# One core GNN and expert layer: counting edges in groups of 4 destinations, with the comparisons made eight chunks at once

### What does this kernel compute?

```python
...
    msg_sum = jax.ops.segment_sum(x[src], dst, num_segments=n)
    deg = jax.ops.segment_sum(jnp.ones((src.shape[0],), x.dtype), dst, num_segments=n)
    agg = msg_sum / jnp.maximum(deg, 1.0)[:, None]
    f = agg @ W_l.T + b_l + x @ W_r.T
    f = jax.nn.gelu(f, approximate=False)
...
    return f + x                    # after a layer norm of f
...
x = x + gnn(layernorm(x), edges)
x = x + experts(layernorm(x))       # top-1 routing, capacity 977, relu, two matmuls
```

### What does the change do?

Counting uses groups of 4 destinations (196 keys, GD = 4) and 28 tiles (T = 28) in place of 8 destinations (392 keys) and 24 tiles. This gives 2052 chunks in place of 1508, 28 x 32 = 896 code loads in place of 384, and 422 gathers in place of 518. Two groups share a PSUM bank and are copied out together. VectorE makes the one-hot rows of a batch of eight chunks by two `tensor_tensor` comparisons in place of sixteen `tensor_scalar` ones, with a fourth buffer of batches. Each tile's codes have a semaphore of their own. The search for the first edge of each group has 8 rounds in place of 4, and its results stay spread over the partitions. The order of SyncE's program behind the code loads, and the place of `general()`, are as before.

```diff
-T = 24
-GD = 8
+T = 28
+GD = 4
 TG = P // GD
 GW = GD * NT
 NG = T * TG
-KEY_UNIT = 1.0 / GD
+PAIR = 2
+PG = TG // PAIR
+KEY_UNIT = 1.0 / 8
...
-HOT_BATCHES = 3
+HOT_BATCHES = 4
...
-    chunk, source, gathered, pace, lag = 0.20, 0.23, 0.24, 5.1, 2
+    chunk, source, gathered, pace, lag = 0.12, 0.23, 0.24, 6.0, 2
...
+            sp.wait_ge(starts_found, 2)
+            sp.dma_start(start_table.rearrange("(p r) -> p r", p=P), starts[:, 0, :]).then_inc(starts_stored, 16)
+            sp.dma_start(load_table.rearrange("(p r) -> p r", p=P), starts[:, 1, :]).then_inc(loads_stored, 16)
+            sp.wait_ge(loads_stored, 16)
+            sp.dma_start(start_row, load_table[0:NCAP].rearrange("(a c) -> a c", a=1)).then_inc(starts_ready, 16)
             sp.wait_ge(starts_stored, 16)
-            sp.dma_start(start_row, start_table.rearrange("(a c) -> a c", a=1)).then_inc(starts_in, 16)
-
-            start = [sp.alloc_register(f"sp_start{q}") for q in range(TG)]
-
-            def count_codes(t, k):
-                sp.load(start, start_row[0:1, t * TG:(t + 1) * TG])
+            sp.dma_start(next_start[0:P - 1, :], start_table[1:1 + (P - 1) * ROUNDS].rearrange("(p r) -> p r", p=P - 1)
+                         ).then_inc(next_start_in, 16)
+
+            start = [sp.alloc_register(f"sp_start{q}") for q in range(16)]
+
+            def count_codes(t):
                 at = TILE_COL[t]
                 for q, c in enumerate(GROUP_CHUNKS[t]):
-                    first = sp.snap(start[q], min_val=0, max_val=E - P * c)
+                    if q % 16 == 0:
+                        sp.load(start, start_row[0:1, t * TG + q:t * TG + q + 16])
+                    first = sp.snap(start[q % 16], min_val=0, max_val=E - P * c)
                     sp.dma_start(codes[:, at:at + c], code_table[bass.ds(first, P * c)].rearrange("(p c) -> p c", p=P)
-                                 ).then_inc(codes_in[k], 16)
+                                 ).then_inc(codes_in[t], 16)
                     at += c
...
             for t in range(1, 4):
-                count_codes(t, 1)
+                count_codes(t)
             for u in range(3, NT - T):
                 gather_ixs(u, 1)
             for t in range(4, T):
-                count_codes(t, 2)
+                count_codes(t)
...
-                    if first and g >= COUNT_BANKS:
+                    if first and half == 0 and g >= COUNT_BANKS:
                         pe.wait_ge(counts_taken, g - COUNT_BANKS + 1)
-                    done = nc.tensor.matmul(pC[g % COUNT_BANKS][:, 0:GW], hot[:, slot, 0:P], hot[:, slot, P:HOT],
-                                            start=first, stop=last)
-                    if last:
+                    done = nc.tensor.matmul(pC[g % COUNT_BANKS][:, half * GW:(half + 1) * GW], hot[:, slot, 0:P],
+                                            hot[:, slot, P:HOT], start=first, stop=last)
+                    if last and half == PAIR - 1:
                         done.then_inc(counts_ps1, 1)
...
-                for q in range(TG):
-                    g = t * TG + q
+                for q in range(PG):
+                    g = t * PG + q
                     act.wait_ge(counts_ps1, g + 1)
-                    at = counts[:, t % 2, :, q * GD:(q + 1) * GD]
-                    of = pC[g % COUNT_BANKS][:, 0:GW].rearrange("p (h d) -> p h d", d=GD)
+                    at = counts[:, t % 2, :, q * PAIR * GD:(q + 1) * PAIR * GD].rearrange("p h (g d) -> p h g d", g=PAIR)
+                    of = pC[g % COUNT_BANKS][:, 0:PAIR * GW].rearrange("p (g h d) -> p h g d", g=PAIR, d=GD)
...
-                dve.wait_ge(codes_in[0 if t == 0 else 1 if t < 4 else 2],
-                            16 * TG * (1 if t == 0 else 3 if t < 4 else T - 4))
+                dve.wait_ge(codes_in[t], 16 * TG)
...
-                for h in range(n):
-                    nc.vector.tensor_scalar(hot[:, at + h, 0:P], lane16[:, :], lane_dup[:, b % 2, c + h:c + h + 1], None,
-                                            ALU.is_equal)
-                    done = nc.vector.tensor_scalar(hot[:, at + h, P:HOT], key16[:, :], key_dup[:, b % 2, c + h:c + h + 1],
-                                                   None, ALU.is_equal)
+                for v, like, of, w in ((hot[:, at:at + n, 0:P], lane16, lane_dup, P), (hot[:, at:at + n, P:HOT], key16, key_dup, GW)):
+                    done = nc.vector.tensor_tensor(
+                        v.rearrange("p n (a b) -> p n a b", b=4),
+                        like[:, :].rearrange("p (a b) -> p a b", b=4).unsqueeze(1).to_broadcast([P, n, w // 4, 4]),
+                        of[:, b % 2, c:c + n, :].unsqueeze(2).to_broadcast([P, n, w // 4, 4]), ALU.is_equal)
                 done.then_inc(hots_ready, 1)
```

More of the change, by code:

```diff
@@ L76 @@
 PATTERN_COL = [sum(sum(p) for p in PATTERNS[:k]) for k in range(len(PATTERNS) + 1)]
-LARGE = [q for q in range(TG) if GROUP_CHUNKS[0][q] * P > MOST]
+PAIR_CHUNKS = [[sum(c[q * PAIR:(q + 1) * PAIR]) for q in range(PG)] for c in GROUP_CHUNKS]
+LARGE = [q for q in range(PG) if max(GROUP_CHUNKS[0][q * PAIR:(q + 1) * PAIR]) * P > MOST]
 assert LARGE == list(range(len(LARGE))) and max(c for tile in GROUP_CHUNKS[1:] for c in tile) * P <= MOST
 BATCH = 8
-HOT_BATCHES = 3
+HOT_BATCHES = 4
 HOT = P + GW
@@ L98 @@
 FB_P = ROW_EDGES // FB_COLS
-assert EDGE_ROWS * ROW_EDGES == E == EP * EN and EN % ROW_EDGES == 0 and NG % (32 * ROUNDS) == 0
+assert EDGE_ROWS * ROW_EDGES == E == EP * EN and EN % ROW_EDGES == 0 and NCAP <= (P - 1) * ROUNDS
 BATCHES = [(t, c0, min(BATCH, TILE_CHUNKS[t] - c0)) for t in range(T) for c0 in range(0, TILE_CHUNKS[t], BATCH)]
@@ L137 @@
 TILE_DONE = [BLOCK_STEP[(GATHER_COL[u + 1] - 1) // COLS] for u in range(NT - T)]
-LARGE_STEP = max(k for k, (t, c0, _) in enumerate(BATCHES) if t == 0 and c0 < sum(GROUP_CHUNKS[0][q] for q in LARGE))
+LARGE_STEP = max(k for k, (t, c0, _) in enumerate(BATCHES) if t == 0 and c0 < sum(PAIR_CHUNKS[0][q] for q in LARGE))
 OVER_STEP, OVER_PE_STEP, KEEP_STEP = LARGE_STEP + 3, LARGE_STEP + 4, LARGE_STEP + 6
@@ L154, in batch_end @@
     t, c0, n = BATCHES[k]
-    q = CHUNK_GROUP[t][c0 + n - 1]
-    return t * TG + q if c0 + n == TILE_CHUNKS[t] or CHUNK_GROUP[t][c0 + n] != q else None
+    q = CHUNK_GROUP[t][c0 + n - 1] // PAIR
+    return t * PG + q if c0 + n == TILE_CHUNKS[t] or CHUNK_GROUP[t][c0 + n] // PAIR != q else None
 def block_end(j):
@@ L256, in gnn_moe @@
         start_table = nc.dram_tensor("start_table", (ROUNDS * P,), I32).ap()
+        load_table = nc.dram_tensor("load_table", (ROUNDS * P,), I32).ap()
+        room_table = nc.dram_tensor("room_table", (ROUNDS * P,), F32).ap()
         range_table = nc.dram_tensor("range_table", (EDGE_ROWS, 2), I32).ap()
@@ L293, in gnn_moe @@
         o += GATHER_COLS
[L294 to L297, removed]
         bases = stage_flat[:, o:o + PATTERN_COL[-1] // 2 + 1].bitcast(F16)
         o += PATTERN_COL[-1] // 2 + 1
[L300 to L303, removed]
+        start_row = stage_flat[0:1, o:o + NCAP].bitcast(I32)
+        o += NCAP
         assert o <= 2 * G * ROW, o
+        o = NT * P + HOT_BATCHES * BATCH * HOT // 2
+        decoded = [rows_flat[:, o + k * PART:o + (k + 1) * PART] for k in range(3)]
+        o += 3 * PART
+        lane_dup, key_dup, rel_dup = (
+            rows_flat[:, a:a + 4 * n].bitcast(F16).rearrange("p (b n k) -> p b n k", b=2, k=4)
+            for a, n in ((o, PART), (o + 4 * PART, PART), (o + 8 * PART, max(GATHER_CHUNKS))))
+        assert o + 8 * PART + 4 * max(GATHER_CHUNKS) <= NT * ROW
         onehot = sb("onehot", [P, ONEHOTS, COLS, P], F16)
@@ L309, in gnn_moe @@
         thresholds = sb("thresholds", [P, ROUNDS])
-        row_found = sb("row_found", [P, 5, ROUNDS])
+        row_found = sb("row_found", [P, 6, ROUNDS])
         row_ix = sb("row_ix", [P, ROUNDS], I32)
-        starts = sb("starts", [P, ROUNDS], I32)
+        starts = sb("starts", [P, 2, ROUNDS], I32)
+        next_start = sb("next_start", [P, ROUNDS], I32)
+        room = sb("room", [P, ROUNDS])
         next_first = sb("next_first", [EP, 2], I32)
@@ L356, in gnn_moe @@
         logits = routing[:, 0:NT * X].rearrange("p (t e) -> p t e", e=X)
+        dst_ix = routing[:, 0:GATHER_COLS].bitcast(I32)
         small = routing[:, NT * X:].rearrange("p (k t) -> p k t", k=6)
-        start_row = routing[0:1, 0:ROUNDS * P].bitcast(I32)
-        assert ROUNDS * P <= NT * X + 6 * NT
         fill = sb("fill", [P, ROW])
@@ L369, in gnn_moe @@
         o += EDGE_ROWS + ROUNDS * ROW_EDGES
-        below = sums_flat[:, o:o + EDGE_ROWS]
-        o += EDGE_ROWS
+        below = sums_flat[:, o:o + max(EDGE_ROWS, ROUNDS * ROW_EDGES)]
+        o += max(EDGE_ROWS, ROUNDS * ROW_EDGES)
         w_r_sb = sums_flat[:, o:o + DK * D].rearrange("p (k d) -> p k d", k=DK)
@@ L376, in gnn_moe @@
         o += 2 * D
-        room_row = sums_flat[0:1, o:o + NCAP]
-        o += NCAP
+        room_row = sums_flat[0:1, o:o + ROUNDS * P]
+        o += ROUNDS * P
```

(105 more changed lines are left out.)

### What does the profiler show before the change?

One profiled execution on the slowest core, in us unless ns is written; L12 is line 12 of the kernel. 1 busy time (PEld: TensorE's weight loads), 2 busy tenths in 40 slices (PEclk: granted clock), 3 DMA queues, 4 the chain that ended last, 5 costly groups with the idle time before them and its releaser, 6 DMA issues.

```text
span 1684.2 us, 26071 instructions
## 1 busy us (share of the span) xinstructions
PE 1326.1 (79%) x7551; PEld 953.2 (57%) x7551; DVE 1221.7 (73%) x4846; ACT 450.3 (27%) x951; POOL 743.0 (44%) x731
## 2 busy tenths in 40 slices
PE   0366556787889999989899779960099999999996
PEld 0254223454556677767677668850056776677664
DVE  5995999998989999998987168881115654465436
ACT  1455201111222333323323245420032122212220
POOL 2546754777677777777777000006501211121012
PEclk9878898999989999999999888755599999999998
DMA  7256433444833333333333371015302022211200
GB/s 229 93 176 211 107 71 57 88 88 107 257 87 102 100 100 98 98 98 101 101 101 101 100 241 50 25 53 188 98 4 89 24 82 90 86 51 66 92 6 8
DMA packets 158508, 165.28 MB, mean 98 GB/s; under 512 B 76502, under 2 KB 134032, under 8 KB 157614
## 3 DMA queue, kind: packets, MB, share of 16 engines
q1 hardware_dynamic: 125982, 83.24, 16.6%
q0 software_dynamic: 30928, 79.61, 15.9%
q10 hardware_dynamic: 1472, 0.96, 0.3%
HBM read 118.09 MB, written 49.09 MB: 99 GB/s over the span
## 4 chain that ended last, share of the span: by engine, by line
PE 40%; DVE 23%; SPq 12%; POOL 11%; issue 9%; DMA 4%; ACT 1%; DVEq 0%; POOLq 0%; ACTq 0%
PE pH L942 13%; PE pR L955 12%; SPq L522 8%; DVE rows L1278 8%; POOL gath L724 8%; DVE rows L1276 5%; PE pR L893 2%; POOL slot_table L743 2%; PE pT L771 2%; PE pR L790 2%; PE pR L819 2%; PE pR L820 2%; SPq L518 1%; PE pG L910 1%; DMA res_table<-gath 1%
## 5 line engine op out<-in xcount | busy, mean ns | idle before, releaser
L724 POOL DMA_INDIRECT gath<-xn_table,stage x518 | 546.6, 1055 | 208.8 <-issue 151.1
L1278 DVE TENSOR_SCALAR rows<-key,stage 128x392 f16<-128x392 f16 x1508 | 500.3, 332 | 0.0
L1276 DVE TENSOR_SCALAR rows<-lane,stage 128x128 f16<-128x128 f16 x1508 | 370.5, 246 | 3.9 <-PE pT L804 2.6
L819 PE MATMUL pR<-res,rows 128*128 128x257 f16 x1176 | 266.8, 274 | 0.7 <-DVE sums L1327 0.7
L820 PE MATMUL pR<-res,rows 128*128 128x256 f16 x1176 | 266.4, 273 | 0.0
L757 POOL DMA_INDIRECT out_rows<-res,stage x64 | 70.6, 1103 | 398.5 <-DVE res L1519 338.2
L804 PE MATMUL pH<-rows 128*128 128x392 f16 x785 | 167.6, 348 | 75.9 <-DVE rows L1278 75.8
L1022 ACT ACTIVATE rows<-pH 128x392 f16<-128x392 f32 x190 | 92.3, 498 | 344.6 <-PE pH L804 344.2
L804 PE MATMUL pT<-rows 128*128 128x392 f16 x723 | 150.7, 338 | 37.6 <-DVE rows L1278 37.4
L804 PEld LDWEIGHTS pH<-rows 128*128 128x128 f16 x785 | 75.9, 102 | 137.5 <-DVE rows L1278 81.6
L743 POOL DMA_INDIRECT slot_table<-rows,slot_ix x49 | 49.0, 1000 | 234.3 <-DVEq L1481 219.7
(11 more groups left out here) (188 smaller groups left out, 1933.2 us busy)
## 6 DMA issues: line engine op xcount, KB each, us to landing
gath<-xn_table,stage POOLq DMA_INDIRECT x518
gath<-in_L_ffn_w SPq DMA_DIRECT2D x8, 1024.0 KB, 6.3
res<-in_L_ffn_w SPq DMA_DIRECT2D x8, 1024.0 KB, 7.5
slot_table<-fill SPq DMA_DIRECT2D x1, 7930.0 KB
stage<-slot_table SPq DMA_DIRECT2D x8, 910.0 KB
rows<-in_x SPq DMA_DIRECT2D x6, 1024.0 KB, 12.8
xn_table<-res SPq DMA_DIRECT2D x6, 1024.0 KB
rows_table<-rows SPq DMA_DIRECT2D x6, 1024.0 KB, 7.1
```

The costliest lines, as they stand in the source:

```text
L724: nc.gpsimd.indirect_dma_start(gath[:, (j % SLOTS) * COLS + k % COLS, 0:2 * D], None, xn_table, bass.IndirectOffsetOnAxis(ap=src_ix[:, k:k ...
L819: nc.tensor.matmul(pD[:, 0:CNT], of, pieces[:, h, D:D + CNT], start=first, stop=False)
L1276: nc.vector.tensor_scalar(hot[:, at + h, 0:P], lane16[:, :], lane_dup[:, b % 2, c + h:c + h + 1], None, ALU.is_equal)
L1278: done = nc.vector.tensor_scalar(hot[:, at + h, P:HOT], key16[:, :], key_dup[:, b % 2, c + h:c + h + 1], None, ALU.is_equal)
```

### How long did it take before?

| what | value |
|---|---|
| median of three runs | 1687.28 us |
| profiled execution, its own time | 1685.93 us |
| its span | 1684.2 us |
| busy: PE, DVE, POOL, ACT | 1326.1, 1221.7, 743.0, 450.3 us |
| chunks counted, gathers | 1508, 518 |
| code loads issued by SyncE (line 522) | 384 |
| stretch 200 to 300 us: busy PE, DVE | 62.23, 99.19 us |
| stretch 600 to 700 us: busy PE (786 matmuls), DVE, POOL (75 gathers) | 97.77, 99.34, 77.45 us |
| the loop of `general()`, first gather (line 734) | starts at 480.2 us |

### What was predicted before the run?

VectorE bounds the stretch before; then SyncE's loads, ending near 720 us, plus up to 35 us of fill hold the loop until 755 us. The stretch ends near 1225, not 954.85: 1687 + 270 = 1957 us; predicted 1950, between 1880 and 2005.

### Faster or slower?

Slower: a run takes 22.9% more time than it did.

| kernel | median us | lowest to highest | ratio to before, 95% interval |
|---|---|---|---|
| before | 1687.72 | 1681.61 to 1688.46 | |
| changed | 2072.88 | 2070.39 to 2076.94 | 1.2294 [1.2259, 1.2329] |

The account below looks back on a forecast made before the run.

Parts of the forecast that it names:

- the code loads move onto the path: Ahead of tile 6, the loop of general() waits for SyncE's loads; VectorE and TensorE stand still from 370 to 755 us.
- SyncE needs 0.61 us a load, 550 us for 900: SyncE's 864 code and 36 index loads take 0.61 us each, 550 us, ending near 720 us.
- this stretch of loads starts at 165 us: SyncE issued tiles 1 to 23 and index loads from 165.1 us before; ending near 720 us assumes that start.
- TensorE needs 467 us behind the stop and GpSimd 405 us: After the stop: 4170 x 0.112 us on TensorE, 300 gathers x 1.35 us on GpSimd; the stretch ends near 1225 us.
- VectorE's relief: In the stretch from 170 to 950 us, comparisons cost at most 0.26 us a chunk; alone, it would end 110 us earlier.
- the smaller groups cost it: Rival from a follow-up, no chance given: smaller groups themselves cost the time; with loads issued early, still more than 1687 us.
- The rival named in the prediction: At the loop of general(), faster or early loads make the stop vanish: about 1575 us; chance 0.07 of over 0.5% faster.

Follow-up runs that it names:

- the kernel with both edits: The changed kernel with the loop's small loads issued ahead of tile 4's code loads and the row of first edges moved by 3 words: 1584.95 us, ratio 0.9369.

### Why the direction was right and the size too small

**The main cause.** The change made the kernel slower, 2072.88 us for 1687.72 us, because VectorE, TensorE and GpSimd stand still for 506, 504 and 488 us inside the run. They come to a fixed loop ahead of tile 6 of the counting. It waits for three small loads that SyncE issues behind all its code loads and an 8 MB fill. With groups of 4 destinations and 28 tiles there are 896 code loads in place of 384. VectorE is at the loop by 374 us, and the small loads are issued at 873 to 874 us. With nothing changed but the place of these loads in SyncE's program, ahead of tile 4's code loads, the kernel took 1647.62 us: 425 us come back, less than the 506 us because SyncE's code loads, the last of them at 888 us, then hold each tile (VectorE waits 141.5 us for codes).

**That the code loads move onto the path, and what the kernel does then: right.** The prediction had VectorE and TensorE at the loop near 370 us (measured: 374 and 382 us), up to 35 us for the fill (31 us from the last code load to the loop), 470 us from there to the end of the sums (880.5 to 1341.35 us, 461 us) and some 730 us behind them (727 us).

**That SyncE needs 0.61 us a load, 550 us for 900: wrong, and this is the term that failed.** This term gave the 550 us in which SyncE gets through 864 code loads and 36 index loads. It took 659 us, from 190.1 to 849.3 us, 0.73 us each. The figure of 0.61 us was a mean of the kernel before, and it held within it a load of 16 registers at 0.97 us for every 16 code loads. In the changed kernel such a load takes 3.27 us, and 54 of them belong to the 900: 54 x 2.30 = 124 us. The cause is where the row of first edges begins. The change moved it from the start of one tile to word 2877 of another. With the row moved on by 3 words, to word 2880, the load took 0.98 us, 900 loads took 541 us (0.60 us each) and the kernel took 1950.08 us. The kernel before, its row moved from word 0 to word 1, had loads of 3.27 us too and took 1743.74 us where it took 1690.75 us beside it. Without this term the forecast of 1950 us would have held. Nothing in the trace of the kernel before could give it, since all of its 24 loads of 16 registers start at a multiple of 16 words, but the full diff has the row moved from `routing` into `stage`.

**That this stretch of loads starts at 165 us, as before: wrong by 25 us.** It began at 190.1 us, and at 186.0 us with the row moved on to word 2880. In the changed kernel the first register load comes at 126.6 us in place of 115.9 us; the search for the first edges ahead of it has 8 rounds in place of 4. Behind it tile 0's loads, 32 in place of 16, hold SyncE for 20.1 us in place of 8.6 us. How the 25 us divide was not tried. With the row moved on, other terms made up for the late start: 541 us of loads where 550 were predicted, 31 us to the loop for 35, 462 us behind it for 470. That this kernel comes within 1 us of the forecast is luck, though no term of it is off by more than 21 us.

**That TensorE needs 467 us behind the stop and GpSimd 405 us: near in the total, by two prices that were off in opposite directions.** The prediction took 0.112 us a matmul and 1.35 us a gather. The 0.112 us don't follow from the row that it names (97.77 us for 786 matmuls is 0.124 us). Behind the stop of the changed kernel TensorE was busy 434 us with 4187 matmuls, 0.104 us each. GpSimd made 302 gathers in 433 us, 1.43 us each, and waited 0.6 us for TensorE in all, where TensorE waited 16 us for gathers; TensorE's last 25 us come behind the last gather. So both were nearly full, and the 461 us measured for 470 predicted do not bear out TensorE alone as the bound. In the whole stretch of the kernel with both edits GpSimd took 639 us for 422 gathers, where the prediction had 570 us.

**That VectorE's relief is real but doesn't show: right.** The comparisons fell from 577 to 207 ns a chunk in their rows. With the small loads issued early and the row moved on, the kernel took 1584.95 us, 106 us less than the kernel before, near the 110 us that the prediction set for this part. There VectorE no longer bounds: between 500 and 600 us it is busy 76.50 us, TensorE 99.10 us, and GpSimd 79.25 us with some 21 us of issue.

**The rival, that the smaller groups cost it:** had 544 more chunks and 392 more source matmuls been the cause, any order of loads would have stayed above 1687 us. Both kernels with the loads early are below it, so this is refuted. The rival named in the prediction, that the stop vanishes of itself, did not come: the timeline has the small loads behind the last code load and the fill.

The Trainium skill ("Runtime: NRT & Kernel Launch", Instruction fetch mechanics) puts a TENSOR_LOAD at about 200 ns a register, even in bulk. Where this page of the Trainium skill says what such a load is (The ~15µs preamble/postamble breakdown), it speaks of loads from HBM. Here the row lies in SBUF, so it is not the same case. The number agrees with the trace for the row that begins at word 1 or 2877 (3.27 us / 16 = 204 ns) and not for the one that begins at word 0 or 2880 (0.97 us / 16 = 61 ns); here the measurement decides.

### What carries over to other kernels?

Count what a change adds to each issuing engine's own list, and then look for anything small that stands behind it in program order and that others wait for: here three loads of no size held VectorE for 506 us. Price the list by its parts (333 ns for a transfer, the register load beside it), not by the mean spacing, since one part can change alone. When every engine stands idle but for one queue, move the awaited item ahead in that queue before judging the rest of the change. Here that alone made a kernel 23% slower into one 2.6% faster, and with the row's start put right as well the change was worth 106 us.

### What did the runs show of the hardware?

- A load of 16 registers from SBUF by SyncE takes 0.97 to 0.98 us when the row starts at word 0 or 2880 of its tile, and 3.27 us when it starts at word 1 or 2877. Every load takes the next 16 words of the row, so all loads of one kernel start alike. A load of one register took 0.27 to 0.30 us in both kernels, whichever word it read (in the changed kernel 21 words, one after the other). Which starts are slow beyond these two was not tried.
- SyncE's code loads were issued at 136 to 140 in 100 us with the other engines idle, and at 128 to 132 with them at work (the same row start, 3.27 us a register load).
- GpSimd's gathers took 1194 ns on the mean in the changed kernel and 1055 ns before. With SyncE's program changed and the stop gone they took 1198 to 1232 ns. The cause was not sought. It bears on the time, since in the changed kernel and in the two with the stop gone GpSimd gathers nearly without a pause but for 0.30 us of issue before each.
- The granted clock of TensorE read 0.50 (the 1.2 GHz level) while it stood still from 400 to 800 us. TensorE began again at 885.9 us; the clock read 0.50 from 880 to 890 us, 0.76 from 890 to 900 us and 1.00 (2.4 GHz) from 900 to 910 us and on to 1000 us. So the stop left a slow tail of some 10 us.
